# The shared expert's place, the router's polynomial and the way of the first probabilities, in an attention and mixture-of-experts kernel

## The diff under test

The rows of the weight tensor are reordered so that the shared expert is number 0 and the routed experts are 1 to 32. Its two halves skip the multiplication by probabilities: GpSimd computes `h = up * gated` and `h_low` for it, with two semaphores of their own. TensorE does `gate_up` of expert 1's first half ahead of the seven transposes and of its second half behind them, then both `down` of the shared expert, both `gate_up` of expert 2, both `down` of expert 1. The two broadcasting matmuls and their two copies are gone; every routed expert's probabilities are loaded from DRAM. The polynomial in the router is evaluated with `scalar_tensor_tensor` steps (33 linked steps become 29), and the clip of half 0 stands ahead of the step that waits for the square root. A third load of weights is issued at the start.

```diff
             def load_probs(e, i):
                 sp.wait_ge(scaled, 2 * (e - RING + 1) + credit["scaled"])
-                sp.dma_start(p_wide[:, i, :], probs_dram[ds(e, 1), :].partition_broadcast(P))\
+                sp.dma_start(p_wide[:, i, :], probs_dram[ds(e - 1, 1), :].partition_broadcast(P))\
                     .then_inc(p_loaded[i], 16)
 
...
             load_weights(0, 0)
             load_weights(1, 1)
+            load_weights(2, 2)
             sp.wait_ge(chain, ROUTER_STEPS)
             sp.dma_start(probs_dram, probs_T[:, :]).then_inc(probs_stored, 16)
...
@@ -1987,7 +1989,8 @@
                 for i in range(RING):
                     if not (first and i == 0):
                         load_probs(RING * k + i, i)
-                    load_weights(RING * k + i + 2, (i + 2) % RING)
+                    if not (first and i == 0):
+                        load_weights(RING * k + i + 2, (i + 2) % RING)
...
         def _(gp):
-            gp.sem_inc(scaled, credit["scaled"])
+            gp.sem_inc(scaled, credit["scaled"] + SHARED)
             ln_pool(gp, minus_half)
+            for half in range(SHARED):
+                gp.wait_ge(silu_done, half + 1)
+                gp.wait_ge(up_clipped, half + 1 + credit["clipped"])
+                nc.gpsimd.tensor_tensor(h[:, half, :], up[:, half, :], gated[:, half, :], ALU.mult)\
+                    .then_inc(shared_ready, 1)
+            for half in range(SHARED):
+                gp.wait_ge(h_high_ready, half + 1)
+                nc.gpsimd.tensor_tensor(h_low[:, half, :], h[:, half, :], h_high[:, half, :].bitcast(F32), ALU.subtract)\
+                    .then_inc(shared_split, 1)
 
             def body(k, first):
                 for j in range(2 * RING):
                     i, half, v = j // 2, j % 2, 2 * RING * k + j
-                    if first and i == 0:
-                        gp.wait_ge(p_first_copied, half + 1)
-                    else:
-
-                        gp.wait_ge(p_loaded[i], 16 * (k + 1 - int(i == 0)))
+                    if first and j < SHARED:
+                        continue
+                    gp.wait_ge(p_loaded[i], 16 * (k + 1 - int(i == 0)))
                     gp.wait_ge(silu_done, v + 1)
...
             def down(k, j, start, stop):
                 i, half, v = j // 2, j % 2, 2 * RING * k + j
-                pe.wait_ge(h_split, v + 1 + credit["h_split"])
+                if start and j < SHARED:
+                    pe.wait_ge(shared_split, j + 1)
+                else:
+                    pe.wait_ge(h_split, v + 1 + credit["h_split"])
                 for c in range(NC):
                     cols = slice(2 * DIM + c * P, 2 * DIM + (c + 1) * P)
                     last = three(psum[:, DOWN + 2 * half + c, 0:HN], w_high[:, i, cols], w_low[:, i, cols],
@@ -2057,27 +2070,30 @@
                 last.then_inc(down_done, 1)
 
...
-            for j in range(2):
+            for j in range(3):
                 gate_up(0, j)
             pe.wait_ge(chain, ROUTER_STEPS - 2)
             for i in range(RT):
                 last = nc.tensor.transpose(psum[0:E, i // 4, (i % 4) * P:(i % 4 + 1) * P], probs[:, i, :],
                                            ident[:, :])
             last.then_inc(flipped, 1)
+            gate_up(0, 3)
             pe.wait_ge(chain, ROUTER_STEPS)
-            for half in range(2):
-
-                nc.tensor.matmul(psum[:, 2 + half, 0:HN], ones[0:1, :], probs_T[0:1, half * HN:(half + 1) * HN],
-                                 start=True, stop=True).then_inc(p_first, 1)
-            pe.wait_ge(p_first_copied, 2)
+            for j in range(SHARED):
+                down(0, j, True, False)
+            for j in range(4, 2 * RING):
+                gate_up(0, j)
+            for j in range(SHARED, 2 * RING - 2):
+                down(0, j, False, False)
 
             def body(k, first):
+                if first:
+                    return
                 for j in range(2 * RING):
-                    if not (first and j < 2):
-                        gate_up(k, j)
+                    gate_up(k, j)
                     if j >= 2:
-                        down(k, j - 2, first and j < 4, False)
-                    elif not first:
+                        down(k, j - 2, False, False)
+                    else:
                         down(k - 1, 2 * RING - 2 + j, False, False)
...
-            def high(v, half):
-                act.wait_ge(h_ready, v + 1)
+            def high(v, half, wait_shared=False):
+                if wait_shared:
+                    act.wait_ge(shared_ready, half + 1)
+                else:
+                    act.wait_ge(h_ready, v + 1)
                 act.wait_ge(down_done, v - 1 + credit["down_done"])
                 copy(h_high[:, half, :], h[:, half, :]).then_inc(h_high_ready, 1)
...
                     v = 2 * RING * k + j
                     silu(v, j % 2)
-                    if first and j == 1:
-                        for half in range(2):
-                            act.wait_ge(p_first, half + 1)
-                            copy(p_wide[:, 0, half * HN:(half + 1) * HN], psum[:, 2 + half, 0:HN])\
-                                .then_inc(p_first_copied, 1)
                     if not (first and j == 0):
-                        high(v - 1, (j - 1) % 2)
+                        high(v - 1, (j - 1) % 2, first and j - 1 < SHARED)
...
-            def clip(v, half):
+            def clip(v, half, after_shared=False):
                 dve.wait_ge(gate_up_done, v + 1)
+                if after_shared:
+                    dve.wait_ge(shared_ready, half + 1)
                 V.tensor_scalar(gate[:, half, :], psum[:, GATE_UP + 2 * half, 0:HN], ALPHA, -ALPHA, ALU.min, ALU.max)\
                     .then_inc(gate_clipped, 1)
                 V.tensor_scalar(up[:, half, :], psum[:, GATE_UP + 2 * half + 1, 0:HN], ALPHA, -ALPHA, ALU.min,
                                 ALU.max).then_inc(up_clipped, 1)
...
             link(V.tensor_tensor(big[:, :, :], mask[:, :, :], u[:, :, :], ALU.mult))
+            link(V.tensor_scalar(small[:, :, :], u[:, :, :], 1 / 5, None, ALU.mult))
+            for term in (-1 / 4, 1 / 3, -1 / 2, 1.0):
+                link(V.scalar_tensor_tensor(small[:, :, :], small[:, :, :], term, u[:, :, :], ALU.add, ALU.mult))
             dve.wait_ge(act_chain, 2)
             link(V.tensor_tensor(big[:, :, :], big[:, :, :], lnw[:, :, :], ALU.mult))
-            link(V.tensor_scalar(small[:, :, :], u[:, :, :], 1 / 5, -1 / 4, ALU.mult, ALU.add))
-            for term in (1 / 3, -1 / 2, 1.0):
-                link(V.tensor_tensor(small[:, :, :], small[:, :, :], u[:, :, :], ALU.mult))
-                link(V.tensor_scalar(small[:, :, :], small[:, :, :], term, None, ALU.add))
-            link(V.tensor_tensor(small[:, :, :], small[:, :, :], u[:, :, :], ALU.mult))
-            link(V.tensor_scalar(mask[:, :, :], u[:, :, :], 1 / 64, None, ALU.is_lt))
             link(V.tensor_tensor(small[:, :, :], small[:, :, :], big[:, :, :], ALU.subtract))
-            link(V.tensor_tensor(small[:, :, :], small[:, :, :], mask[:, :, :], ALU.mult))
+            link(V.scalar_tensor_tensor(small[:, :, :], u[:, :, :], 1 / 64, small[:, :, :], ALU.is_lt, ALU.mult))
             link(V.tensor_tensor(small[:, :, :], small[:, :, :], big[:, :, :], ALU.add))
 
             link(V.scalar_tensor_tensor(big[:, :, :], logit[:, :, :], 0.0, small[:, :, :], ALU.max, ALU.add))
             assert steps[0] == SOFTPLUS_STEPS, steps
             link(V.memset(ranked[:, :, E:E + 4], -1e30))
+            clip(0, 0)
             dve.wait_ge(router_loaded, 32)
             dve.wait_ge(act_chain, 3)
             link(V.tensor_tensor(ranked[:, :, 0:E], score[:, :, :], e_bias[:, :].unsqueeze(1).to_broadcast([P, RT, E]),
                                  ALU.add))
-            for j in range(2):
-                clip(j, j)
+            clip(1, 1)
             for t in range(RT):
                 V.max(top[:, t, :], ranked[:, t, 0:E])
             link(V.memset(small[:, :, :], 0.0))
@@ -2213,7 +2226,9 @@
             link(V.tensor_copy(probs_T[0:E, 0:4 * P], psum[0:E, 0, 0:4 * P]))
             link(V.tensor_copy(probs_T[0:E, 4 * P:N], psum[0:E, 1, 0:N - 4 * P]))
 
-            def multiply(v, half):
+            def multiply(v, half, after_shared=False):
+                if after_shared:
+                    dve.wait_ge(shared_split, half + 1)
                 dve.wait_ge(scaled, v + 1 + credit["scaled"])
                 dve.wait_ge(up_clipped, v + 1 + credit["clipped"])
                 dve.wait_ge(h_split, v - 1 + credit["h_split"])
@@ -2230,10 +2245,9 @@
                     if j % 2 == 1 and not (first and j == 1):
                         split(RING * k + j // 2 + 1, (j // 2 + 1) % RING)
                     if not (first and j < 2):
-                        clip(v, j % 2)
-                    if not (first and j == 0):
-                        multiply(v - 1, (j - 1) % 2)
```

(23 more changed lines are left out.)

## The program it belongs to

```python
x = x + xattn(layernorm(x), ctx_2048, ...)      # x: (16, 56, 256), cross attention, unchanged
flat = layernorm(x).reshape(-1, 256)            # 896 tokens
logits = flat @ router_w.T                      # 32 experts
scores = sqrt(softplus(logits))
_, idx = top_k(scores + expert_bias, 4)
topv = take_along_axis(scores, idx, axis=1)
probs = scattered(topv / (topv.sum(-1) + 1e-20))     # 896 x 32, zero where not chosen
def swiglu(x, wg, wu, wd):                      # wg, wu: (128, 256), wd: (256, 128)
    g, u = clip(x @ wg.T, -7, 7), clip(x @ wu.T, -7, 7)
    return silu(g) * u @ wd.T
out = sum over e of probs[:, e, None] * swiglu(flat, gate_w[e], up_w[e], down_w[e])
out = out + swiglu(flat, shared_gate_w, shared_up_w, shared_down_w)
x = x + out
```

## The kernel as it stood

| what | value |
| --- | --- |
| time, median of 3 (lowest to highest) | 1924.05 us (1923.73 to 1924.66) |
| profiled execution: time / span | 1923.51 / 1921.7 us |
| TensorE matmul busy | 1757.4 us, 91% of the span |
| VectorE / GpSimd / ScalarE busy | 1400.8 / 1147.9 / 985.4 us |
| mean granted TensorE clock | 0.972 |
| stretch 1654.0 to 1663.7 us: TensorE / VectorE busy | 0.00 / 8.71 us |
| stretch 1663.7 to 1670.7 us: TensorE / VectorE busy, granted clock | 5.02 / 2.41 us, 0.50 |
| stretch 1670.7 to 1674.7 us: TensorE busy, granted clock | 3.99 us, 0.61 |
| stretch 1674.7 to 1900.0 us: TensorE busy, granted clock | 225.30 of 225.3 us, 1.00 |

### Profiler output for the unedited kernel

The page is one execution under the profiler, slowest core; times in us unless marked ns, Lnnn a source line. Parts: engine busy times, 40 slices in busy tenths (PEclk is TensorE's granted clock), DMA queues, the critical chain, the costliest instruction groups (busy, mean ns, idle before and its releaser), DMA issues. The chain is left out here.

```text
span 1921.7 us, 30704 instructions
## 1 busy us (share of the span) xinstructions
PE 1757.4 (91%) x8735; PEld 1537.2 (80%) x8735; DVE 1400.8 (73%) x2586; ACT 985.4 (51%) x1659; POOL 1147.9 (60%) x987
## 2 busy tenths in 40 slices
PE   7899979999999999999999999999992998699998
PEld 6566669888888888888898898888892887588887
DVE  4344477977978878878878879788772565577777
ACT  3354445555655655655555556556552553244443
POOL 1000178888788788788888887887862331133333
PEclk8999989999999999999999999999996999699999
DMA  3365564465554665554554565556535782133332
GB/s 109 106 214 205 193 174 111 110 120 117 122 121 112 129 128 117 122 131 115 115 134 108 115 127 125 116 115 130 101 89 187 249 275 86 64 117 108 121 108 80
DMA packets 417360, 251.19 MB, mean 131 GB/s; under 512 B 350267, under 2 KB 368827, under 8 KB 415516
## 3 DMA queue, kind: packets, MB, share of 16 engines
q1 hardware_dynamic: 417308, 250.55, 50.9%
HBM read 187.71 MB, written 60.10 MB: 129 GB/s over the span
## 5 line engine op out<-in xcount | busy, mean ns | idle before, releaser
L1322 ACT ACTIVATE p_high<-psum,key_rms 128x448 fp32r<-128x448 f32 x384 | 244.9, 638 | 396.9 <-PE psum L1145 396.8
L1143 PE MATMUL psum<-p_high,c_high 128*128 128x448 f32 (+1 forms) x768 | 287.9, 375 | 47.8 <-DVE p_low L1405 47.8
L1405 DVE TENSOR_TENSOR p_low<-psum,p_high 128x448 fp32r<-128x448 f32 x384 | 236.4, 616 | 99.8 <-ACT psum L1324 98.6
L1143 PE MATMUL psum<-u_high,c_high 128*128 128x448 f32 x768 | 286.0, 372 | 20.3 <-DVE psum L1416 14.0
L1144 PE MATMUL psum<-u_low,c_high 128*128 128x448 f32 x768 | 282.8, 368 | 0.0
L1145 PE MATMUL psum<-u_high,c_low 128*128 128x448 f32 x768 | 281.8, 367 | 0.0
L1145 PE MATMUL psum<-p_high,c_low 128*128 128x448 f32 (+1 forms) x768 | 281.4, 366 | 0.0
L1144 PE MATMUL psum<-p_low,c_high 128*128 128x448 f32 (+1 forms) x768 | 281.0, 366 | 0.0
L1416 DVE COPY psum<-beta_wide 128x448 f32<-128x448 f32 x416 | 259.4, 627 | 20.5 <-DMA beta_wide<-absorbed_biases 4.7
L1617 POOL TENSOR_TENSOR c_low<-stage,c_high 128x512 fp32r<-128x512 f32 x208 | 274.0, 1317 | 0.0
L1324 ACT ACTIVATE psum<-psum,key_rms 128x448 f32<-128x448 f32 x384 | 232.5, 606 | 0.0
(11 more groups left out here) (246 smaller groups left out, 4026.8 us busy)
## 6 DMA issues: line engine op xcount, KB each, us to landing
stage<-in_ctx SPq DMA_DIRECT2D x210, 256.0 KB, 2.8
averages<-o_raw SPq DMA_DIRECT2D x64, 448.0 KB, 5.2
o_stage<-averages SPq DMA_DIRECT2D x32, 896.0 KB, 5.6
u_raw<-absorbed_queries SPq DMA_DIRECT2D x60, 448.0 KB, 5.6
absorbed_queries<-u_stage SPq DMA_DIRECT2D x14, 1792.0 KB, 6.8
beta_wide<-absorbed_biases SPq DMA_DIRECT2D x32, 448.0 KB, 5.0
recip_wide<-reciprocals SPq DMA_DIRECT2D x32, 448.0 KB, 4.0
p_wide<-probs_by_expert SPq DMA_DIRECT2D x32, 448.0 KB, 3.6
```

The source lines that it names most:

```text
L1143: nc.tensor.matmul(out, high, rhigh, start=start, stop=False, **kw)
L1322: nc.scalar.activation(p_high[:, probs_slot(u), :], src, ACT.Exp, scale=key_rms[:, t:t + 1])
L1405: return nc.vector.tensor_tensor(out, a, b, ALU.subtract)
```

## Measured

Run time stayed within half a per cent, down by 0.22%.

| what | before | after |
| --- | --- | --- |
| median of 20 runs (lowest to highest) | 1924.21 us (1920.56 to 1926.26) | 1920.3 us (1914.72 to 1924.05) |
| ratio after to before, 95% interval | | 0.9978 (0.9971 to 0.9985) |
| profiled execution: time / span | 1923.51 / 1921.7 us | 1918.63 / 1916.8 us |
| first router matmul, from the span's start | 1640.11 us | 1635.36 us |
| from there to the end of the span | 281.6 us | 281.4 us |

The change makes the kernel 0.22% faster, by 4.2 us (0.0022 x 1924) with an interval of 2.9 to 5.6 us; the medians themselves differ by 3.9 us. The last two lines don't fit that: in these two executions the changed part took the same time, and nearly all of the 4.9 us between the spans (1640.11 - 1635.36 = 4.75) arose in the attention, whose code is the same. The experiments take this up.

A forecast was written before the change was run, and what follows sets the result against it. TensorE was taken to set the end behind the router: 7.6 - 1.0 - 0.95 - 2.9 = 2.8 us gained, up to 0.4 more from sooner loads. Forecast 1921.0 us, range 1919.0 to 1923.3 us.

The forecast's parts named there:

- likeliest case: Whole kernel: time within 0.2% of before, chance 0.57; faster by over 0.2% had 0.36, slower by over 0.2% 0.07.
- The router chain: VectorE's router steps: fused polynomial saves 1.24 us, early clip fills a 0.40 us wait; probabilities ready about 1.6 us earlier.
- One reading in it: Router polynomial on VectorE: four 0.28 us and one 0.39 us steps drop, others become 0.39 us ones, summed to 1.24 us.
- The third `gate_up`: TensorE behind the router: no longer waits for the broadcast, starts near 1663.1 us instead of 1670.71, 7.6 us earlier.
- The transposes behind it: TensorE after the third gate_up: the delayed transposes took 1.68 us, should take about 1.0 at the higher clock.
- That `gate_up` itself: Third gate_up on TensorE: takes the same 3.95 us as before, in the low clock.
- The wait for the shared expert's second half: TensorE waits about 0.95 us, since GpSimd's low part sits behind a Silu that needs the third gate_up.
- The waits at expert 1's two `down` steps: TensorE waits about 0.65 and 1.9 us there, expert 1's scaled gates being late by the load.
- The load itself: Probabilities through DRAM: store near 1669.4 us, loads issued near 1671.3, landing some 4.5 us later.
- The wait at the next `down`: TensorE at the down step after expert 1's two: waits about 0.35 us.
- without idle time to the very end: TensorE behind the router: from 1674.7 us on it has no idle time worth naming and sets the end.
- The way to the other side: Probabilities land 6 us after issue, gaps keep clock low through another gate_up (1.5 us each): gain gone, about 1924.5 us.

## Review

### Why the prediction was right, and which terms were off

The prediction was 1921.0 us within 1919.0 to 1923.3; the medians of 20 runs are 1920.3 against 1924.21, and the sign and the mechanism held. Its likeliest case was a change of less than 0.2%; the measured 0.22%, with an interval from 0.15 to 0.29%, lies on both sides of that bound. Both kernels were profiled twice, once each in the first timing and once each in a later one; "first" and "second profile" mean these. "From the router on" is the time from the first router matmul to the end of the span, the part that the change touches, and expert 1 is the first routed expert.

The main cause of the gain: TensorE, which sets the end from the router on, takes up `gate_up` of expert 1 7.4 us earlier (23.20 instead of 30.60 us behind the first router matmul), because it no longer waits for the transposes, the copies and the broadcast of the first probabilities. 1.4 to 1.6 of these come from the shorter router chain and the rest from the new order of the work. The main cause of its being no more than 4.2 us: the probabilities now go through DRAM, they leave 4 us later than they could since a `gate_up` stands ahead of the transposes, and TensorE stands still for 2.8 to 3.5 us at the two `down` steps of expert 1, which come late with them. How the net gain divides between the two parts is not shown: with the shorter chain alone the kernel was 2.3 us faster (0.6 to 4.0), as much as the whole change timed beside it (ratio 0.9988 both), and with the new order alone 1.7 us (0 to 3.5), with nothing gained from the router on in its trace (281.7 us against 281.6 and 282.9).

Point by point:

- The router chain, said to be 1.6 us shorter: 1.61 us in the trace of the kernel with that part alone, which is 2.3 us faster (ratio 0.9988, 0.9979 to 0.9997). One reading in it was wrong: no step of 0.39 us is dropped. There were five steps of 0.28 us and five of 0.39 and there are one and five, so four of 0.28 go, each with 0.03 us to the next, and these alone are the 1.24 us.
- The third `gate_up`, that of expert 1's first half, said to start 7.6 us earlier: 7.4 us. Without the shorter chain it starts 6.0 us earlier, and that kernel is 1.7 us faster (0.9991, 0.9982 to 1.0).
- The transposes behind it, said to cost TensorE 1.0 us at the higher clock: 0.68 us.
- That `gate_up` itself, said to take the same 3.95 us as before: 3.85 us in the first profile and 4.22 in the second, which stayed longer at the lower clock.
- The wait for the shared expert's second half, said to be 0.95 us: 0.77 us.
- The waits at expert 1's two `down` steps (counted between starts, less 2.46 us for a `gate_up` and 1.23 for a `down`), said to be 0.65 and 1.9 us: the first was mis-sized, 1.67 us in the first profile of the changed kernel and 0.99 in the second; the second was 1.84 and 1.85. The load itself was sized within 0.5 us (4.5 us said, 4.94 and 4.27 from issue to use). What was left out is that VectorE's multiply took 1.50 us instead of 0.62: it is released by the end of GpSimd's first multiply, just as GpSimd begins its second, which ends at 1673.75 (1671.48 + 2.27), and VectorE's ends 0.5 us behind it. The second wait's size isn't the load's: the new order puts the two `down` steps next to each other, with 1.23 us of TensorE's work from one start to the next, while VectorE and ScalarE need 2.87 us from the low part of one half to that of the other.
- The wait at the next `down`, said to be 0.35 us: 0.28 us.

With the second profile's terms the sum is 7.42 - 0.27 (a `gate_up` of 4.22 instead of 3.95 us, part of it at the lower clock) - 0.68 - 0.77 - 0.99 - 1.85 - 0.28 = 2.6 us, and from the router on that execution took 279.0 us against 281.6: 2.6 us. The prediction's sum was 2.8. That the sums agree so well is partly luck: the gain was said 0.2 us too large, the transposes and the shared expert's wait together 0.5 too dear, and the wait at expert 1's first `down` and the slower `gate_up` together 0.6 too cheap, and these cancel. The 2.6 us also hang on the executions taken: the second profile of before shows 282.9 us from the router on, and that of the changed kernel is of the fastest of its eleven runs. And TensorE was not without idle time to the very end, as the prediction had it: before, it stood still 2.30 us ahead of its last twelve matmuls, a wait that stayed in the changed kernel.

That the waits come from the load, and not from VectorE's steps behind the copies, was shown: with expert 1's probabilities loaded ahead from other data both waits vanish and the kernel is 4.2 us faster than the changed one (ratio to before 0.9966, 0.9952 to 0.9979, against 0.9988, 0.9979 to 0.9997). That the order on TensorE delays the load was shown too: with the transposes ahead of that `gate_up`, and nothing else changed, the store leaves about 4 us earlier, the three waits vanish and the ratio to before is 0.9951 (0.9937 to 0.9965) instead of 0.9988, 7.1 us less; from the router on the trace shows 4.7 us less.

The way to the other side that the prediction named (gaps that let the clock fall) was real and its size about right (1.5 us said for a `gate_up` at the lower clock): behind the two waits of 1.67 and 1.84 us the first profile of the changed kernel has a stretch at a granted clock of 0.50, 1.2 GHz, and that `down` and the `gate_up` behind it take 5.27 us from start to start (2.40 + 2.87) where the second profile has 3.96 (1.32 + 2.64): 1.3 us. At the end it happened again: the last twelve matmuls follow an idle time of 2.19 us and the first of them takes 0.74 us, where in the first profile of before 2.30 us of idle left the clock up. In the second profile of before the clock was down there too, behind 2.27 us.

```profile
1907.47 0.74 PE L2033 MATMUL psum<-h_high,e_high 128*128 128x448 f32 x1 [2.19 <-DVE h_low L2239]
```

```profile
1913.17 0.47 PE L2023 MATMUL psum<-h_high,e_high 128*128 128x448 f32 x1 [2.30 <-DVE h_low L2224]
```

The first of these rows is of the changed kernel, the second of the kernel before, both in their first profile. These dips, 1.3 us in the middle and 0.8 at the end (9.33 us from there to the end of the span instead of 8.53), are most of why the first two profiles show 281.4 and 281.6 us from the router on, and no gain. All eight profiles, counted from the first router matmul in us:

| kernel | start of the 60th matmul from the end | end of the span |
| --- | --- | --- |
| before, two profiles | 260.8, 261.1 | 281.6, 282.9 |
| changed, two profiles | 259.8, 258.2 | 281.4, 279.0 |
| shorter chain alone | 259.8 | 281.6 |
| new order alone | 260.8 | 281.7 |
| changed, expert 1's probabilities ready | 255.2 | 277.0 |
| changed, transposes ahead of expert 1's `gate_up` | 253.5 | 274.3 |

What stays open: the medians and the traces don't give the same sizes (for the change 4.2 us in the first timing and 2.3 in the second, against 2.6 between two traces; for the transposes first 7.1 against 4.7). A part of it is which execution was profiled: the changed kernel's second profile is 3.2 us below the median of its runs, that with the transposes first 0.9 below. How often the clock dips was not measured over many executions.

### What to carry to other kernels

When the engine that sets the end stands still for a chain, ask of each block put into the gap whether it stands ahead of a small step that starts a long transfer: here a 4 us block ahead of the transposes cost 7 us by the medians and 4.7 by the traces. In the reverse order that block started 0.3 us later, and the same gap was filled. For changes of some 0.2%, count from a landmark ahead of the changed part in more than one profile before saying where the time went: identical code reached that landmark 3.8 us apart. Short waits of the matmul engine cost more than their length when the clock falls behind them.

### What the runs showed of the hardware

- VectorE and GpSimd got in each other's way on tiles in SBUF. VectorE's multiply of 128x448 took 1.50 us while GpSimd was at its second multiply, and 0.62 us elsewhere; in both profiles of the changed kernel GpSimd's second multiply was already under way when it began. With the transposes first VectorE's began at 1670.73 and took 0.62 us, and GpSimd's second, which began at 1670.77, took 1.60 us where one took 1.13 to 1.16 alone. The Trainium skill, SBUF — State Buffer, section "SBUF: two separate sides", describes one shared port pair and "an exclusive lock, not a bandwidth split", by which the one that starts later waits for the whole instruction of the other. By that rule, the trace agrees: in each pair the one that began first isn't slowed, and the other's extra time (0.88 and about 0.47 us) is near the time in which both were under way (1.02 and 0.58).
- The granted clock fell to 0.50 behind an idle time of 2.19 us and not behind one of 2.30, and fell behind waits of 1.5 to 1.6 us in one execution and not behind 0.83 and 1.59 in another. In the kernel before it was up behind 2.30 us at the end of one execution and down behind 2.27 at the end of the other. The Trainium skill, TensorE: Matmul & The Clock Gate, section "What's actually happening", says that a clock gate follows how busy the engine has recently been, and that its window doesn't reset when a kernel starts. That fits these pairs, in which equal code and nearly equal gaps met different clocks; no run here moved the start on purpose. The identical kernel of before also reached the router at 1640.11 and at 1636.35 us; whether the clock did that is not shown.
